# Inverse norms by Ln and Exp on ScalarE, and the normalising multiply on GpSimd in place

### Which function is being tuned?

```python
def l2norm(t):
    return t / jnp.maximum(jnp.linalg.norm(t, axis=-1, keepdims=True), 1e-12)
...
def attn_layer(x, Wqkv, qs, ksc, Wo):
    b, n, _ = x.shape
    qkv = x @ Wqkv
    q, k, v = jnp.split(qkv, 3, -1)
    ...
    q = l2norm(q) * qs
    k = l2norm(k) * ksc
    freqs, scale = rotary_tables(n)
    cos, sin = (jnp.cos(freqs), jnp.sin(freqs))
    q = q * cos * scale + rotate_half(q) * sin * scale
    inv = 1.0 / scale
    k = k * cos * inv + rotate_half(k) * sin * inv
    out = local_attention(q, k, v)
    out = out.transpose(0, 2, 1, 3).reshape(b, n, INNER)
    return out @ Wo
...
for i in range(DEPTH):
    x = attn_layer(shift_tokens(x), Wqkv[i], q_scale[i], k_scale[i], Wo[i]) + x
    x = ffn_layer(shift_tokens(x), ln_g[i], ln_b[i], W1[i], b1[i], W2[i], b2[i]) + x
```

### Which lines change?

The power on GpSimd is replaced by Ln and Exp with scale -0.5 on ScalarE, one iteration later, between the copy of v and the exponentials of the softmax. GpSimd only guards the sums of squares, for q and k in one instruction of 128x32. The rotation sums go into `normed` instead of `rot`, and GpSimd multiplies there in place, q and then k, at the start of its iteration; VectorE no longer multiplies. ScalarE names the table set that holds both Ln and Exp once at the start and after each Gelu. Waits on semaphores follow the new owners of the buffers.

```diff
@@ -1057,7 +1058,7 @@
                     "exp_done": 1, "v_copied": 1, "squared": 2, "probs_t_ready": 1, "qkt_copied": 2, "out_copied": 1,
                     "max_ready": 1, "centred": 1, "qk_normed": 2, "products_ready": 2, "norms_ready": 2,
                     "sums_inverted": 2, "att_ready": 2, "y_added": 1,
-                    "rotated": 2, "norms_guarded": 2, "inv_norms_ready": 2}
+                    "rotated": 2, "norms_guarded": 1, "logs_ready": 1, "inv_norms_ready": 1}
         per_seq = {"ffn_turned": 1, "ffn_back": 1, "gate_done": 3, "a_done": 3, "w2_done": 1,
                    "ys_hi_ready": 1, "y_tok_ready": 1, "xn_ready": 1, "gelu_done": 3,
                    "stats_ready": 1, "aggregated": 1, "var_ready": 1, "y_hat_ready": 1, "shift_ready": 1, "prod_ready": 3, "seq_done": 1,
@@ -1070,10 +1071,11 @@
         CONST_LOADS, FFN_LOADS = 16 * 4, 16 * 11
         PE_MADE = ("scores_done", "v_projected", "qk_projected", "probs_turned", "qk_turned", "out_turned", "pv_done", "wo_done",
                    "ffn_turned", "ffn_back", "gate_done", "a_done", "w2_done")
-        ACT_MADE = ("exp_done", "v_copied", "squared", "probs_t_ready", "qkt_copied", "out_copied", "ys_hi_ready", "y_tok_ready", "y_hat_ready", "xn_ready", "gelu_done")
-        DVE_MADE = ("max_ready", "centred", "qk_normed", "products_ready", "norms_ready", "sums_inverted", "att_ready", "y_added",
+        ACT_MADE = ("exp_done", "v_copied", "squared", "probs_t_ready", "qkt_copied", "out_copied", "ys_hi_ready", "y_tok_ready", "y_hat_ready", "xn_ready", "gelu_done",
+                    "logs_ready", "inv_norms_ready")
+        DVE_MADE = ("max_ready", "centred", "products_ready", "norms_ready", "sums_inverted", "att_ready", "y_added",
                     "stats_ready", "aggregated", "var_ready", "shift_ready", "prod_ready", "seq_done")
-        POOL_MADE = ("rotated", "norms_guarded", "inv_norms_ready", "ys_ready", "rstd_ready")
+        POOL_MADE = ("rotated", "norms_guarded", "qk_normed", "ys_ready", "rstd_ready")
 
         def credit(eng, made):
 
@@ -1429,6 +1431,13 @@
                     dst = q_t[:] if a == 0 else k_t[:, :, c0:c0 + P]
                     nc.scalar.copy(dst, two(QK_TURN[a]).rearrange("p (c t) -> p c t", t=P)).then_inc(q["qkt_copied"], 1)
 
+                def invert_norms(m):
+                    act.wait_ge(q["norms_guarded"], tile("norms_guarded", m))
+                    nc.scalar.activation(log_norm[:], norm2c[:], ACT.Ln).then_inc(q["logs_ready"], 1)
+                    act.wait_ge(q["logs_ready"], tile("logs_ready", m))
+                    act.wait_ge(q["qk_normed"], tile("qk_normed", m - 1))
+                    nc.scalar.activation(inv_norm[:], log_norm[:], ACT.Exp, scale=-0.5).then_inc(q["inv_norms_ready"], 1)
+
                 def copy_out(m):
                     act.wait_ge(q["out_turned"], tile("out_turned", m))
                     act.wait_ge(q["wo_done"], tile("wo_done", m - 1))
@@ -1462,8 +1471,9 @@
                     for i, (h0, hn) in enumerate(HCH):
                         act.wait_ge(q["gate_done"], seq("gate_done", n, i + 1))
                         nc.scalar.activation(gates[0:hn, i, :], bank[0:hn, FFN_HIDDEN[i], :], ACT.Gelu, bias=b1[0:hn, 3 + i:4 + i]).then_inc(q["gelu_done"], 1)
-                    nc.scalar.activation(table_pick[:, 2:3], table_pick[:, 0:1], ACT.Exp)
-
+                    nc.scalar.preload_act_table_set("natural_log_exp_and_others")
+
+                nc.scalar.preload_act_table_set("natural_log_exp_and_others")
                 act.wait_ge(pads_ready, 2)
                 for part in range(3):
                     split_weights(0, part)
@@ -1473,6 +1483,7 @@
                     n, t = k // TILES, k % TILES
                     if is_tile(k + 1):
                         copy_v(k + 1)
+                        invert_norms(k + 1)
                     if is_tile(k):
                         exponentials(k)
                     if is_tile(k + 2):
@@ -1521,17 +1532,21 @@
                 def rotate(m, a):
 
                     pool.wait_ge(q["products_ready"], tile("products_ready", m, a + 1))
+                    pool.wait_ge(q["qk_turned"], tile("qk_turned", m - 1, a + 1))
                     for half in range(2):
                         to, of = slice(32 * half, 32 * half + 32), slice(32 - 32 * half, 64 - 32 * half)
-                        last = nc.gpsimd.tensor_tensor(of_heads(rot, a)[:, :, to], of_heads(rot, a)[:, :, to], of_heads(sines, a)[:, :, of], ALU.add)
+                        last = nc.gpsimd.tensor_tensor(of_heads(normed, a)[:, :, to], of_heads(rot, a)[:, :, to], of_heads(sines, a)[:, :, of], ALU.add)
                     last.then_inc(q["rotated"], 1)
 
-                def invert_norms(m, a):
-                    cols = slice(a * HEADS, (a + 1) * HEADS)
-                    pool.wait_ge(q["norms_ready"], tile("norms_ready", m, a + 1))
-                    nc.gpsimd.tensor_scalar(norm2c[:, cols], norm2[:, cols], 1e-24, None, ALU.max).then_inc(q["norms_guarded"], 1)
-                    pool.wait_ge(q["norms_guarded"], tile("norms_guarded", m, a + 1))
-                    nc.gpsimd.tensor_tensor(inv_norm[:, cols], norm2c[:, cols], g.minus_half[:, cols], ALU.pow).then_inc(q["inv_norms_ready"], 1)
+                def guard_norms(m):
+                    pool.wait_ge(q["norms_ready"], tile("norms_ready", m))
+                    nc.gpsimd.tensor_scalar(norm2c[:], norm2[:], 1e-24, None, ALU.max).then_inc(q["norms_guarded"], 1)
+
+                def normalise(m, a):
+                    pool.wait_ge(q["rotated"], tile("rotated", m, a + 1))
+                    pool.wait_ge(q["inv_norms_ready"], tile("inv_norms_ready", m))
+                    nc.gpsimd.tensor_tensor(of_heads(normed, a), of_heads(normed, a), inv_norm[:, a * HEADS:(a + 1) * HEADS].unsqueeze(2).to_broadcast([P, HEADS, HD]),
+                                            ALU.mult).then_inc(q["qk_normed"], 1)
 
                 def invert_deviation(n):
                     pool.wait_ge(q["var_ready"], seq("var_ready", n))
@@ -1543,6 +1558,9 @@
                     n, t = k // TILES, k % TILES
                     if t == 2 and is_seq(n - 1):
                         invert_deviation(n - 1)
+                    if is_tile(k + 1):
+                        normalise(k + 1, 0)
+                        normalise(k + 1, 1)
                     if is_tile(k + 2):
                         rotate(k + 2, 0)
                         rotate(k + 2, 1)
@@ -1550,8 +1568,7 @@
                         pool.wait_ge(q["rotated"], tile("rotated", k + 2))
                         read_sequence(n + 1)
                     if is_tile(k + 2):
-                        invert_norms(k + 2, 0)
-                        invert_norms(k + 2, 1)
+                        guard_norms(k + 2)
 
             @block.vector
             def _(dve):
@@ -1588,18 +1605,11 @@
                     nc.vector.tensor_tensor(scores[:].rearrange("p c a k -> p a c k"), src, top[:].unsqueeze(3).to_broadcast([P, 2, CH, WIN]),
                                             ALU.subtract).then_inc(q["centred"], 1)
 
-                def normalise(m, a):
-                    dve.wait_ge(q["rotated"], tile("rotated", m, a + 1))
-                    dve.wait_ge(q["inv_norms_ready"], tile("inv_norms_ready", m, a + 1))
-                    dve.wait_ge(q["qk_turned"], tile("qk_turned", m - 1, a + 1))
-                    nc.vector.tensor_tensor(of_heads(normed, a), of_heads(rot, a), inv_norm[:, a * HEADS:(a + 1) * HEADS].unsqueeze(2).to_broadcast([P, HEADS, HD]),
-                                            ALU.mult).then_inc(q["qk_normed"], 1)
-
                 def products(m, a):
                     if m % PER_LAYER == 0 and a == 0:
                         dve.wait_ge(tables_ready, m // PER_LAYER + 1)
                     dve.wait_ge(q["squared"], tile("squared", m, a + 1))
-                    dve.wait_ge(q["qk_normed"], tile("qk_normed", m - 1, a + 1))
+                    dve.wait_ge(q["rotated"], tile("rotated", m - 1, a + 1))
                     src = two(QK[a]).rearrange("p (h d) -> p h d", d=HD)
                     for out, row in ((rot, 2 * a), (sines, 2 * a + 1)):
                         last = nc.vector.tensor_tensor(of_heads(out, a), src, table[:, m % TILES, row, :].unsqueeze(1).to_broadcast([P, HEADS, HD]), ALU.mult)
@@ -1607,6 +1617,7 @@
 
                 def sum_squares(m, a):
                     cols = slice(a * HEADS, (a + 1) * HEADS)
+                    dve.wait_ge(q["norms_guarded"], tile("norms_guarded", m - 1))
                     nc.vector.tensor_reduce(norm2[:, cols], of_heads(squares, a), AX, ALU.add).then_inc(q["norms_ready"], 1)
 
                 def divide(m, i):
@@ -1661,9 +1672,6 @@
                     n, t = k // TILES, k % TILES
                     if is_tile(k):
                         centre(k)
-                    if is_tile(k + 1):
-                        normalise(k + 1, 0)
```

(2 more changed lines are left out.)

### What did one profiled run look like?

How to read it: one execution, slowest core, us unless ns; L and a number is a source line. 1 busy time by engine, 2 the same in 40 slices (tenths; PEclk the granted TensorE clock), 3 DMA queues, 4 the chain that set the end, 5 groups by cost and what they waited for, 6 DMA issues and landing times. The chain is left out here.

```text
span 4829.9 us, 167150 instructions
## 1 busy us (share of the span) xinstructions
PE 4200.5 (87%) x70698; PEld 3369.7 (70%) x70890; DVE 3623.1 (75%) x5894; ACT 2544.7 (53%) x3896; POOL 2849.9 (59%) x2141
## 2 busy tenths in 40 slices
PE   6997799999999999999999999999997749668667
PEld 5885677777777777777777777777775338558447
DVE  4445888888888888888888888888885564564554
ACT  2232455655566555665556655566554316546435
POOL 2123777777777777777777777767773037516025
PEclk9777999999999999999999999999999869868878
DMA  0001222232222322232222322222221021222022
GB/s 25 0 0 38 76 64 62 65 79 74 63 64 62 91 64 64 67 81 68 63 64 77 75 64 63 67 69 68 64 63 43 2 59 48 70 60 55 13 63 75
DMA packets 214199, 281.51 MB, mean 58 GB/s; under 512 B 58878, under 2 KB 103717, under 8 KB 212741
## 3 DMA queue, kind: packets, MB, share of 16 engines
q1 hardware_dynamic: 203972, 251.85, 20.1%
q0 software_dynamic: 9536, 19.55, 1.5%
HBM read 54.88 MB, written 18.28 MB: 15 GB/s over the span
## 5 line engine op out<-in xcount | busy, mean ns | idle before, releaser
L1526 POOL TENSOR_TENSOR local_rot<-local_rot,local_sines 128x512 f32<-128x512 f32 x768 | 955.1, 1278 | 828.4 <-DVE local_sines L1605 828.4
L1534 POOL TENSOR_TENSOR local_inv_norm<-local_norm2c,minus_half 128x16 f32<-128x16 f32 x384 | 1126.9, 2935 | 31.9
L1413 ACT COPY local_v_tile<-local_bank 128x1024 f32<-128x1024 f32 x192 | 195.1, 1016 | 716.3 <-PE local_bank L1186 706.5
L1184 PE MATMUL local_bank<-local_wqkv_hi,local_ys_hi 128*128 128x512 f32 x1152 | 490.8, 426 | 23.6 <-POOL local_ys_lo L1517 10.4
L1262 PE MATMUL local_bank<-ident,local_normed 128*128 128x128 f32 x3072 | 405.2, 275 | 90.1 <-DVE local_sines L1605 79.7
L1595 DVE TENSOR_TENSOR local_normed<-local_rot,local_inv_norm 128x1024 f32<-128x1024 f32 x384 | 455.1, 1217 | 32.3 <-issue 25.8
L1605 DVE TENSOR_TENSOR local_rot<-local_bank,local_table 128x1024 f32<-128x1024 f32 x384 | 466.0, 1214 | 7.0 <-issue 7.0
L1605 DVE TENSOR_TENSOR local_sines<-local_bank,local_table 128x1024 f32<-128x1024 f32 x384 | 465.2, 1211 | 0.0
L1610 DVE TENSOR_REDUCE local_norm<-local_squares 128x16 f32<-128x1024 f32 x384 | 463.4, 1207 | 0.0
L1185 PE MATMUL local_bank<-local_wqkv_lo,local_ys_hi 128*128 128x512 f32 x1152 | 454.0, 394 | 0.0
L1186 PE MATMUL local_bank<-local_wqkv_hi,local_ys_lo 128*128 128x512 f32 x1152 | 452.3, 393 | 0.0
(11 more groups left out here) (420 smaller groups left out, 9047.2 us busy)
## 6 DMA issues: line engine op xcount, KB each, us to landing
local_vals<-local_v_tile SPq DMA_DIRECT2D x1152, 130.0 KB
local_vals<-local_v_tile SPq DMA_DIRECT2D x672, 65.0 KB
local_stage<-in_L_ffn_Wqkv SPq DMA_DIRECT2D x6, 1536.0 KB, 8.5
moe_w<-y_rows SPq DMA_DIRECT2D x32, 256.0 KB, 5.1
moe_w<-in_L_ffn_W SPq DMA_DIRECT2D x3, 2048.0 KB, 9.9
x_rows<-moe_rows SPq DMA_DIRECT2D x12, 512.0 KB, 3.9
local_wo<-in_L_ffn_Wo SPq DMA_DIRECT2D x6, 512.0 KB, 8.6
moe_taken<-x_rows,moe_take POOLq DMA_INDIRECT x149, 2.7
```

The lines of the kernel that those rows point to most:

```text
L1184: nc.tensor.matmul(out, hi, wqkv_hi[:, d0:d1], start=True, stop=False)
L1526: last = nc.gpsimd.tensor_tensor(of_heads(rot, a)[:, :, to], of_heads(rot, a)[:, :, to], of_heads(sines, a)[:, :, of], ALU.add)
L1534: nc.gpsimd.tensor_tensor(inv_norm[:, cols], norm2c[:, cols], g.minus_half[:, cols], ALU.pow).then_inc(q["inv_norms_ready"], 1)
```

### How long did it take before?

| what | value |
|---|---|
| time, median of 3 runs | 4838.18 us (4826.87 to 4840.29) |
| the profiled execution's own time | 4832.08 us |
| its span | 4829.9 us |
| PE busy in the span | 4200.5 us (87%) |
| DVE busy | 3623.1 us (75%) |
| ACT busy | 2544.7 us (53%) |
| POOL busy | 2849.9 us (59%) |
| PE busy from 1600 to 2100 us, inside the local transformer | 473.13 of 500 us |
| DVE, ACT and POOL busy there | 436.25, 302.93 and 365.45 us |
| granted TensorE clock there | 1.00 |
| PE idle before the turning of q and k rows (L1262), released by the products (L1605), whole span | 79.7 us |
| L1534, the power on GpSimd | 384 times, 1126.9 us, mean 2935 ns |
| L1526, the rotation sums on GpSimd | 768 times, 955.1 us, mean 1278 ns |
| L1595, the normalising multiply on VectorE | 384 times, 455.1 us, mean 1217 ns |
| ACT_TABLE_LOAD, a change of ScalarE's function table | mean 1283 ns |

### What was predicted before the run?

The prediction took PE, over 94% busy in fixed order in the local transformer, as the bound. Per sequence 0.9 us lost and 0.45 gained, times 48, about 22 us slower: 4862 us, 8 chances in 10 between 4800 and 4965.

### Did it help?

Run time stayed within half a per cent, up by 0.21%.

| what | before | after |
|---|---|---|
| time, median of 22 runs each | 4836.44 us (4825.11 to 4844.93) | 4845.77 us (4834.56 to 4856.25) |
| ratio to before, 95% interval | | 1.0021 (1.0013 to 1.0029) |
| the profiled execution's own time | 4832.08 us | 4853.62 us |
| its span | 4829.9 us | 4851.5 us |
| PE, DVE, ACT, POOL busy in the span | 4200.5, 3623.1, 2544.7, 2849.9 us | 4214.3, 3201.5, 2596.1, 2415.2 us |

A forecast was written before the change was run, and what follows sets the result against it.

The forecast's parts named there:

- the freed VectorE brings nothing: Local transformer, products before the second turning: they wait for squares that Ln and Exp delay; three tiles in four lose 0.3 us.
- In every fourth tile the powers on GpSimd came late: Local transformer, fourth tile: PE waited 0.96 us instead of 0.21; without the powers it gains about 0.45 us.
- The sum of both: Local transformer, per sequence: 0.9 us lost, 0.45 us gained; times 48, about 22 us slower.
- GpSimd's multiplies have no slack: Before the second turning: two multiplies end just when it starts; if slower, 192 tiles lose up to 1.1 us each, some 200.
- Ln and Exp might reload the function table in each tile: ScalarE, each tile: a smaller danger, 1.28 us a table load, some 500 us.
- The strongest way to the other side: Ln and Exp fit before the centred scores; the products' wait, 79.7 us, returns: 4758 us; chance of over 0.3% faster 0.2.

### Why the prediction had the side right and the size wrong

The measured outcome, 9.3 us slower, is the sum of two things that partly cancel: the 184 tiles behind the eighth lost 27.5 us, mainly because Ln and Exp stand in ScalarE's queue ahead of the exponentials and squares, and the filling of the pipeline gained 13.7 us, because GpSimd's powers are gone from it. The forecast, 4862 us from 4838.18, held only the first.

1. *In an ordinary tile the freed VectorE brings nothing, because the products wait for ScalarE's squares, and Ln and Exp delay those by about 0.3 us.* Right, and the main cause of the loss. VectorE's idle time before the products rose from 7.0 to 464.4 us, of which the profile puts 457.8 on the squares, and the ordinary tile (the first of a sequence, by the median) went from 16.45 to 16.67 us. With the pair moved ahead of the copy of v the kernel took 4811.27 us and TensorE's wait for the products fell from 81.1 to 12.9 us. With an idle pair of the same size put back behind the copy the wait was 82.0 us again (4863.39 us), and with a second idle pair in the changed kernel it took 4909.39 us. The pair, two instructions of 0.23 us with a semaphore between them, cost the ordinary tile 0.37 us in the first comparison and 0.38 us in the second. The loss against the kernel before is less, 0.22 us, because there the multiplies on VectorE ended a little behind the squares: with Ln and Exp early and the multiply back on VectorE the ordinary tile took 16.45 us, with the multiply on GpSimd 16.31 us.

2. *In every fourth tile the powers on GpSimd came late; without them it gains 0.45 us.* Right in kind, too large in size. TensorE's wait before the turning fell from 0.95 to 0.42 us there by the median, and it was the powers: with Ln and Exp early, but the multiply on VectorE as before, it was 0.34 us. Up to the start of the next score products the tile had gained 0.43 us, but as a whole it went from 16.25 to 15.98 us by the mean, 0.27 us. In the score products TensorE sometimes stops for about a microsecond, which the profile puts on nothing but issue, 19 times for 23.1 us before and 25 times for 26.9 us after. Why is open.

3. *The sum of both, 22 us slower.* The recurring part was a little more: losses of 0.28, 0.31 and 0.23 us and a gain of 0.27 us are 26 us for 48 sequences, and the 184 tiles from the eighth to the last lost 27.5 us in all, those at the borders between layers included.

4. *The step that failed: the sum counted steady tiles alone.* The forecast had no term for the filling of the pipeline. There a norm's inverse is not hidden behind anything. Two guards of about 0.27 us and two powers of 2.93 and 3.80 us stood in the chain of the first tile, 7.4 us from the first guard to the last inverse; with Ln and Exp it was 0.84 us. The changed kernel reached its first row maxima 7.7 us sooner and its eighth 13.7 us sooner; one tile among these, in which the second power came late by 2.88 us, took 15.66 instead of 19.39 us. That it is the inverse shows in the kernel that differs from the one before in the way and the time of the inverse alone (Ln and Exp ahead of the copy of v, multiply on VectorE): its first row maxima came 5.7 us and its eighth 11.0 us sooner. A part came by way of TensorE's clock, granted at 0.50 from 484 to 500 us before, and at 1.00 from 488 us on after: TensorE's two turnings, the band product and the score products ahead of the first row maxima took 6.6 us before and 5.4 us after, so about 1.2 of the 7.7 us (an estimate from their rows). 27.5 less 13.7 is 13.8 us in the traces of the local transformer; the medians of the whole kernel say 9.3 us, and the 4.5 us between them are not placed. That the outcome is so small is due to the start alone, which made up for half of what the steady tiles lost.

5. *GpSimd's multiplies have no slack and may cost up to 200 us.* They took 1.91 us each, less than the 2.0 us that was estimated, ended 0.48 us before the turning began in the tile shown, and cost nothing in the steady tiles: with Ln and Exp early the ordinary tile took 16.31 us with them and 16.45 us with the multiply on VectorE. This danger put 4965 us into the range for nothing.

6. *Ln and Exp might reload the function table in each tile.* They did not. The two table loads about each Gelu are 48 and 48 in both kernels, 61.6 us each; the changed kernel has one more, at its start. The Trainium skill, in "ScalarE: Activation LUTs", section "Table sets: the hidden batching unit", says that one set holds both functions, so that Ln followed by Exp needs one load; the trace agrees.

The strongest way to the other side, that Ln and Exp fit into a gap before the centred scores arrive, did not happen where the change put them: the copy of v ended when the scores came, within 0.15 us. Moved ahead of the copy they do fit into a gap. TensorE's wait for the products is then 12.9 instead of 79.7 us, and the kernel is faster than before by 0.55% (0.38 to 0.73%), but not by the whole wait: GpSimd's multiply then holds up VectorE at the five borders between layers, about 15 us against the changed kernel.

### What carries over to other kernels?

Work taken off an engine is worth only what its next instruction can use of it: look for what else that instruction waits for, and when that comes. A small instruction on an engine that is half idle can cost its full time when it stands in the queue between two links of the chain that the busiest engine waits for, so put it where the queue waits anyway. And count the filling of the pipeline apart from its steady tiles, for there each latency is paid in full: here the start, 13.7 us faster, made up for half of the 27.5 us that 184 tiles lost.

### What did the runs show of the hardware?

VectorE's split of the weights, with both inputs in SBUF, took 1.22 us for 128x1024 alone. When GpSimd's multiply ran at the same time two splits took 5.76 us instead of 2.35, and two multiplies 4.87 us instead of 3.76. The numbers fit instructions that take turns: a split that starts 0.19 us behind a multiply of 1.88 us, waits for its end and then runs for 1.22 us takes 2.9 us (an estimate), and the ten splits in question took 2.92 us each. In the run with Ln and Exp ahead of the copy of v this happened at each of the five borders between layers, and raised the time of all 18 splits by 17 us:

```profile
L1596 DVE TENSOR_TENSOR local_wqkv_lo<-local_stage,local_wqkv_hi 128x1024 fp32r<-128x1024 f32 x18 | 38.4, 2165 | 6.4 <-ACT local_wqkv_hi L1395 6.4
```

In the changed kernel the same 18 splits took 21.4 us, but there the multiply was the later one: at each of the five borders a multiply that began 0.4 us behind a split took 2.6 us instead of 1.9. VectorE's instructions that read a bank, the row maxima and the products, took 1.21 to 1.23 us beside a multiply on GpSimd, as they did alone. The Trainium skill, in "SBUF — State Buffer", section "SBUF: two separate sides", states that VectorE instructions with two SBUF inputs and GpSimd's share one pair of ports that the first to start holds for the whole instruction; the trace agrees for the splits and the multiplies. It doesn't for GpSimd's powers (128x16): in the kernel before, 39 normalising multiplies of VectorE, with both inputs in SBUF, ran wholly within a power of 2.93 to 3.00 us and took 1.21 to 1.22 us, as alone. A power that began behind such a multiply did wait: the two that began 0.22 us behind one took 3.80 and 3.79 us.
